# Splitting the weights piece by piece between the steps of the first rounds

## The edit

Each piece becomes a step of its own. A new table `SPLITS` names, for each of the 27 pieces, the step behind which ScalarE and VectorE do it. Pieces 0 to 8 (layer 0) stay together, on ScalarE behind the exponentials and on VectorE behind the mask of round 0. Pieces 9 to 17 (layer 1) go behind projection steps of round 0's batch, pieces 18 to 26 (q, k, v) behind steps of round 1. TensorE waits before `a_proj.0`, `a_proj.2` and `a_proj.4` of round 0 for three pieces more each time (`s_split`), and for whole groups before the first `b_proj.0` and `q.0`. The constants go on VectorE behind `turn_x.2` of round 0. The transfers of the last nine pieces are issued in round 1 ahead of the other loads of that round that come after `adj_in` for layer 1, no longer at its end.

```diff
@@ -68,6 +68,17 @@
         weights.6""",
     "pool": """
         q.0 c_sum.0 v.0 v.1 b_turn.0 q.2 b_apply.0 a_turn.0""",
+}
+
+SPLITS = {
+    "act": """
+        a_scores.0 a_scores.0 a_scores.0 a_scores.0 a_scores.0 a_scores.0 a_scores.0 a_scores.0 a_scores.0
+        a_proj.1 a_proj.1 a_proj.2 a_proj.2 a_proj.3 a_proj.3 a_proj.4 a_proj.4 a_proj.5
+        b_proj.0 b_proj.1 b_proj.2 b_proj.3 b_proj.4 b_proj.5 a_proj.1 a_proj.2 a_proj.3""",
+    "dve": """
+        a_mask.0 a_mask.0 a_mask.0 a_mask.0 a_mask.0 a_mask.0 a_mask.0 a_mask.0 a_mask.0
+        a_proj.1 a_proj.1 a_proj.1 a_proj.1 a_proj.4 a_proj.4 a_proj.4 a_proj.4 a_proj.5
+        b_turn.0 b_turn.0 b_proj.4 b_proj.5 b_proj.5 a_mask.0 a_proj.1 a_proj.4 a_proj.4""",
 }
 
 STAGE_D = ("c_sum", "c_stat", "c_norm", "c_apply", "c_store")
@@ -262,16 +273,21 @@
 
         def pipeline(eng, order, body):
 
-            firsts = (("a_proj", 0, 0), ("b_proj", 0, 1), ("q", 0, 2))
             latest = max(int(word.partition("-")[2] or 0) for word in ORDER[order].split())
+            anchors = SPLITS.get(order, "").split()
             for t in range(NB + 3 + latest):
-                todo = schedule(order, t, NB)
-                for n, step in enumerate(firsts):
-                    if step in todo:
-                        at = todo.index(step)
-                        todo = todo[:at] + [("split", n, t)] + todo[at:]
-                    elif t == n and order == "pool":
-                        todo = [("split", n, t)] + todo
+                todo = []
+                if order == "pool" and t < 3:
+                    todo.append(("split", t, t))
+                for name, k, at in schedule(order, t, NB):
+                    if order == "pe" and (name, k, at) in (("b_proj", 0, 1), ("q", 0, 2)):
+                        todo.append(("split", at, t))
+                    todo.append((name, k, at))
+                    if order == "dve" and (name, k, at) == ("turn_x", 2, 0):
+                        todo.append(("constants", 0, t))
+                    for piece, anchor in enumerate(anchors):
+                        if anchor == f"{name}.{k}" and at == (0, 0, 1)[piece // BATCH]:
+                            todo.append(("split", piece, t))
                 body(t, todo)
 
         block = ctx.enter_context(nc.Block())
@@ -311,6 +327,8 @@
                     else:
                         wait(sp, s_em, 2 * (layer_a(t - 1) + 1))
                     sp.dma_start(adj_in[:, :, :], adj_v[t - 1]).then_inc(s_adj["b"], 16)
+                if t == 1:
+                    load(2)
                 if in_c:
                     stack(t - 2, "k")
                 if in_b:
@@ -335,8 +353,9 @@
 
             def body_and_weights(t):
                 body(t)
-                for n in {0: (0, 1), 1: (2,)}.get(t, ()):
-                    load(n)
+                if t == 0:
+                    load(0)
+                    load(1)
 
             for t in range(NB + 2):
                 body_and_weights(t)
@@ -412,6 +431,8 @@
                     wait(pe, s_proj_rd, 4 * layer_a(t) - 1 + j)
                 if j == 0:
                     pe.wait_ge(s_tx_lo, NC * (t + 1))
+                if t == 0 and j % 2 == 0:
+                    pe.wait_ge(s_split, NC * (j // 2 + 1))
                 projection(layer_a(t), 0, hT_ac, j)
 
             def b_proj(t, j):
@@ -534,13 +555,13 @@
             for row, v in ((v_bias, bv), (g2_row, ln_w[1, :]), (b2_row, ln_b[1, :]), (beta_col, beta)):
                 act.dma_start(row[:, :], v.partition_broadcast(P)).then_inc(s_const, 16)
 
-            def split(_t, n):
-
-                act.wait_ge(s_stage[n], 16 * BATCH)
+            def split(_t, piece):
+
+                n, k = piece // BATCH, piece % BATCH
+                if k == 0:
+                    act.wait_ge(s_stage[n], 16 * BATCH)
                 w = (w_graph[0], w_graph[1], w_qkv)[n]
-                for k in range(BATCH):
-                    nc.scalar.activation(w[0][:, k % NC, k // NC, :], staging[(BATCH * n + k) % len(staging)], ACT.Copy
-                                         ).then_inc(s_w_hi, 1)
+                nc.scalar.activation(w[0][:, k % NC, k // NC, :], staging[piece % len(staging)], ACT.Copy).then_inc(s_w_hi, 1)
 
             def turn_x(t, k):
                 act.wait_ge(s_tx_pe, NC * t + k + 1)
@@ -670,7 +691,7 @@
                 mark(ins)
                 settle()
 
-            def constants():
+            def constants(_t, _k):
 
                 dve.wait_ge(s_pool_c, 6)
                 for e, col in eps_col.items():
@@ -686,17 +707,16 @@
                                           bias_rows[32:32 + LAYERS, m, :], ALU.subtract))
                 link(ve.tensor_scalar(beta_col[:, :], beta_col[:, :], 1.0 / SCALE, None, ALU.mult))
 
-            def split(_t, n):
-
-                if n == 0:
-                    constants()
+            def split(_t, piece):
+
+                n, k = piece // BATCH, piece % BATCH
                 w = (w_graph[0], w_graph[1], w_qkv)[n]
-                for k in range(BATCH):
-                    dve.wait_ge(s_w_hi, BATCH * n + k + 1)
-                    ve.tensor_tensor(w[1][:, k % NC, k // NC, :], staging[(BATCH * n + k) % len(staging)],
-                                     w[0][:, k % NC, k // NC, :], ALU.subtract).then_inc(s_split, 1)
-                dve.wait_ge(s_split, BATCH * (n + 1))
-                dve.sem_inc(s_setup, 1)
+                dve.wait_ge(s_w_hi, piece + 1)
+                ve.tensor_tensor(w[1][:, k % NC, k // NC, :], staging[piece % len(staging)],
+                                 w[0][:, k % NC, k // NC, :], ALU.subtract).then_inc(s_split, 1)
+                if k == BATCH - 1:
+                    dve.wait_ge(s_split, piece + 1)
+                    dve.sem_inc(s_setup, 1)
 
             def turn_x(t, k):
                 dve.wait_ge(s_tx_hi, NC * t + k + 1)
@@ -882,7 +902,7 @@
                 graph_mask(layer_b(t), "b", 16 * t)
 
             steps = {
-                "split": split, "turn_x": turn_x, "turn_h": turn_h, "turn_y": turn_y,
+                "split": split, "constants": constants, "turn_x": turn_x, "turn_h": turn_h, "turn_y": turn_y,
                 "a_scores": lambda t, k: graph_scores(layer_a(t)), "b_scores": lambda t, k: graph_scores(layer_b(t)),
                 "a_mask": a_mask, "b_mask": b_mask,
                 "a_proj": lambda t, k: projection(layer_a(t), k), "b_proj": lambda t, k: projection(layer_b(t), k),
```

## What the kernel has to compute

```python
def layer(h, params):                     # graph layer, run twice (LAYERS = 2), D = 384, S = 256, batch 32
    wl, b_l, ws, b_s, wr, b_r, g, beta = params
    a = softmax(einsum('bid,bjd->bij', h, h) / sqrt(D))
    delta = a * adjacency_matrix
    attn = delta / (sum(delta, -1) + 1e-10)
    hl, hs, hr = h @ wl.T + b_l, h @ ws.T + b_s, h @ wr.T + b_r
    ctx = (attn * upper) @ hl + diagonal(attn)[..., None] * hs + (attn * lower) @ hr
    return relu((ctx - mean(ctx)) / sqrt(var(ctx) + 1e-12) * g + beta)

y = layernorm(x + layer(layer(x)))
q, k, v = split_heads(y @ Wq + bq), split_heads(y @ Wk + bk), split_heads(y @ Wv + bv)   # 12 heads of 32
scores = where(adj > 0, q @ k.T / sqrt(32) + beta * adj, -9e15)
out = layernorm(y + merge_heads(softmax(scores) @ v))
```

## Where the time went without the edit

| | |
|---|---|
| median of 3 runs | 1994.43 us (1994.0 to 1995.43) |
| the profiled execution | 1997.11 us, span 1995.4 us |
| busy: PE / PEld / DVE / ACT / POOL | 94% / 91% / 81% / 63% / 38% |
| granted TensorE clock, mean | 0.97 |
| chain that ended last | PE 79%, DVE 15%, issue 2%, ACT 2% |

### Profiler output for the unedited kernel

How to read it: one execution, slowest core, us unless ns; L and a number is a source line. 1 busy time by engine, 2 the same in 40 slices (tenths; PEclk the granted TensorE clock), 3 DMA queues, 4 the chain that set the end, 5 groups by cost and what they waited for, 6 DMA issues and landing times.

```text
span 1995.4 us, 43610 instructions
## 1 busy us (share of the span) xinstructions
PE 1871.1 (94%) x14656; PEld 1806.1 (91%) x14656; DVE 1625.2 (81%) x5318; ACT 1262.6 (63%) x3612; POOL 754.4 (38%) x778
## 2 busy tenths in 40 slices
PE   4789999999999999999999999999999999999965
PEld 4779999999999999999999999999999999999954
DVE  3458888888888888888888888888888888888864
ACT  2346666666676666667666666766666676666644
POOL 1123343434334343433434343344434434443430
PEclk8789999999999999999999999999999999999975
DMA  3122223333222333322233332223233222333220
GB/s 110 56 72 67 66 63 83 85 84 83 67 65 63 84 84 85 83 67 68 59 85 82 84 86 66 61 65 88 80 83 88 64 61 67 88 81 83 81 48 16
DMA packets 144548, 147.18 MB, mean 74 GB/s; under 512 B 17596, under 2 KB 144328, under 8 KB 144328
## 3 DMA queue, kind: packets, MB, share of 16 engines
q1 hardware_dynamic: 133424, 131.20, 24.7%
q10 hardware_dynamic: 10904, 13.20, 1.8%
HBM read 56.25 MB, written 12.58 MB: 34 GB/s over the span
## 4 chain that ended last, share of the span: by engine, by line
PE 79%; DVE 15%; issue 2%; ACT 2%; SPq 0%; ACTq 0%; POOL 0%; DMA 0%; POOLq 0%; DVEq 0%
PE bank_w L349 41%; PE bank_m L349 10%; PE bank_u L349 7%; PE bank_p L490 7%; PE bank_o L349 5%; PE bank_s L349 4%; DVE pT_lo L843 2%; DVE normed L795 2%; DVE masked L837 2%; DVE normed L781 2%; DVE stats_y L798 2%; PE bank_t L366 1%; PE bank_u L429 1%; PE bank_t L356 1%; PE bank_t L377 1%
## 5 line engine op out<-in xcount | busy, mean ns | idle before, releaser
L635 ACT ACTIVATE prob<-masked,hmin 128x256 f32<-128x256 f32 x768 | 383.8, 503 | 73.5 <-DVE hmin L837 66.5
L837 DVE CUSTOM_DVE_ANT_0 masked<-bank_s,bias_adj 128x256 f32<-128x256 f32 x768 | 292.5, 419 | 71.9 <-PE bank_s L349 67.4
L642 ACT ACTIVATE pT_hi<-bank_p 128x512 f16<-128x512 f32 x384 | 227.8, 593 | 97.4 <-PE bank_p L490 79.0
L843 DVE TENSOR_TENSOR pT_lo<-bank_p,pT_hi 128x512 f16<-128x512 f32 x384 | 262.6, 684 | 13.8 <-ACT pT_hi L642 11.9
L490 PE MATMUL bank_p<-ident,prob 128*128 128x128 f32 x1536 | 242.8, 282 | 23.3 <-DVE pT_lo L843 22.7
L584 ACT ACTIVATE hlrh<-bank_w 128x384 fp32r<-128x384 f32 x256 | 120.7, 483 | 174.8 <-PE bank_w L349 174.8
L935 POOL TENSOR_SCALAR v_rest<-adj_in 128x512 f32<-128x512 f32 x32 | 61.8, 1930 | 412.1 <-issue 397.2
L349 PE MATMUL bank_w<-w_graph0h,hT_ach 128*128 128x384 f32 x576 | 203.7, 354 | 12.3 <-DVEq L699 12.3
L490 PEld LDWEIGHTS bank_p<-ident,prob 128*128 128x128 f32 x1536 | 178.2, 144 | 36.4 <-issue 29.6
L349 PE MATMUL bank_w<-w_graph1h,hT_bh 128*128 128x384 f32 x576 | 201.6, 350 | 5.3 <-DVEq L699 5.3
L742 DVE TENSOR_TENSOR hlrl<-bank_w,hlrh 128x384 fp32r<-128x384 f32 x256 | 141.5, 553 | 69.2 <-ACT hlrh L584 69.2
(11 more groups left out here) (200 smaller groups left out, 5879.7 us busy)
## 6 DMA issues: line engine op xcount, KB each, us to landing
x_in<-in_x SPq DMA_DIRECT2D x64, 384.0 KB, 3.2
adj_in<-in_adj SPq DMA_DIRECT2D x96, 256.0 KB, 3.3
q_st<-qk_hi SPq DMA_DIRECT2D x256, 96.0 KB, 2.2
k_st<-qk_hi SPq DMA_DIRECT2D x256, 96.0 KB, 2.3
q_st<-qk_lo SPq DMA_DIRECT2D x128, 96.0 KB, 2.2
k_st<-qk_lo SPq DMA_DIRECT2D x128, 96.0 KB, 2.2
out<-result ACTq DMA_DIRECT2D x32, 384.0 KB, 2.5
prob<-in_L_gnn_Wl SPq DMA_DIRECT2D x2, 192.0 KB, 3.8
```

The source lines that it names most:

```text
L635: nc.scalar.activation(prob[:, h % 2, i, :], masked[:, i, :], ACT.Exp, bias=hmin[:, i, h:h + 1], scale=-1.0, accum_out=hsum[:, i, h:h + 1] ...
L642: nc.scalar.activation(pT_hi[:, h % 2, :, :].rearrange("p j i -> p (j i)"), bank_p[:, :], ACT.Copy).then_inc(s_pt_hi, 1)
L837: ve.tensor_tensor_reduce(masked[:, i, :], bank_s[:, i * S:(i + 1) * S], bias_adj[:, i, :], -SCALE, BIG, ALU.add, ALU.min, hmin[:, i, h:h ...
L843: ve.tensor_tensor(pT_lo[:, h % 2, :, :].rearrange("p j i -> p (j i)"), bank_p[:, :], pT_hi[:, h % 2, :, :].rearrange("p j i -> p (j i)"), ...
```

## A guess before measuring

TensorE was taken to set the pace, standing idle for split weights in the first three rounds. Gains of 6 + 6 + 4.5 = 16.5 us gave a forecast of 1978 us, range 1973.5 to 1983.

## Timing with the edit

Change in run time: -0.76%.

The changed kernel takes 1979.97 us, median of 4 runs (1977.81 to 1981.72), against 1994.93 us for the kernel before (1994.0 to 1996.54, 4 runs): a ratio of 0.9924, 95% interval 0.9906 to 0.9941, so 15.0 us less. The profiled execution took 1980.52 us with a span of 1978.8 us, 16.6 us less than the span before; that one belongs to an execution of 1997.11 us, which is above all four timed ones, so the pair of spans shows the gain on the large side. The forecast was 1978 us.

The account below looks back on a forecast made before the run.

Parts of the forecast that it names:

- nothing is removed but waits: Whole change: no work is removed, only pieces and constants move; 23.7 us of TensorE idle stood in the first three rounds.
- the gain is made before the steady part: First three rounds: all three gains, 16.5 us in sum, come ahead of the TensorE-bound steady part, which should only shift.
- The first gap: TensorE's 12.3 us idle before layer 0's first projection: 7.4 us won, less 0.5 to 2.2; gain about 6.
- the constants' delay: VectorE, round 0: constants wait for transfers until about 14 us, pushing the scores' maximum back by 0.5 to 2.2 us.
- The gain from waiting for three pieces instead of nine: Before layer 0's first projection: TensorE needs three pieces, not nine, worth 6 x 0.48 us.
- The second gap: Before layer 1's first projection: 5.3 us idle goes, less 0.7 for pieces; gain about 6 with the clock.
- The clock returns earlier behind the second gap: Layer 1's projections: without the idle, the clock is back one projection earlier, worth 1 to 2 us.
- The third gap: Idle before the first q projection: 6.1 us, less 1.4 and 0.3 for pieces; gain about 4.5.
- up to 1 us of clock: The q matmuls behind the third gap may get a better clock, up to 1 us.
- The pieces in round 1: Moved q, k, v pieces: 1.4 us for three on the chain to y, and 0.3 elsewhere.
- The strongest way to the other side: First three rounds: 18 pieces without slack cost 17 us against 11.4 of idle; about 2000 us; slower, chance 0.01.

## Looking back

### Why the prediction was right, and where its steps were off

The main cause of the 15 us is that TensorE stands still less in the first three rounds, where it sets the pace. Its three waits for split weights (rounded parts and rests, 27 pieces) took 12.3, 5.3 and 6.0 us and take 8.4, 0 and 0 now: 15.1 us less idle. Two further terms nearly cancel: 5.2 us from matmuls that no longer run at the half clock behind an idle stretch, and 4.6 us for pieces that now stand on the chain. With the pieces of layer 1 put back in a row ahead of their first projection the kernel took 1985.36 us, with those of q, k and v 1982.37 us, with the constants and the wait for all nine pieces of layer 0 as before 1983.95 us, against 1979.97 us for the change and 1994.93 before.

- **That nothing is removed but waits, and that the gain is made before the steady part.** Right. The lead of the changed kernel over the one before is 16.0 us at the first scores of attention and 16.6 us at the end of the profiled executions, and between them it stays within 14.5 and 16.4 us.
- **The first gap gives 6 us: 7.4 less 0.5 to 2.2 for the constants.** It gave 4.1. The mis-sized term is the constants' delay. I took the transfers to be done at about 14 us, from the end of the DMA traffic before; the constants' wait ended at 15.20 us, when a transfer of 0.5 KB landed 8.34 us after its issue. Thus the maximum of the scores went from 15.68 to 18.98 us, 3.3 us later. Part of this is the execution: in three other kernels with the constants in the same place the last transfer landed at 14.05, 14.89 and 14.92 us, and in the earliest of them the maximum started at 17.83, inside the forecast delay. With only the constants put back the first projection started 1.5 us later, and when they waited for nothing but their own transfers, with beta fetched ahead of three larger rows, it started at 21.44 us instead of 23.84. The gain from waiting for three pieces instead of nine, 2.9 us in the forecast, held: nine pieces took 4.32 us, three 1.51, and with the constants put back, but three pieces waited for, the first projection started at 25.33 us, where the kernel before has 27.93. The page DMA: Bandwidth & Descriptors of the Trainium skill, section Queues, rings and completion order, says that on each DMA engine the descriptors of a ring are taken in order; the trace agrees, as beta, the transfer of 0.5 KB, issued last and behind three rows of 192 KB each, landed at 15.20 us, and with beta ahead of them it was the last of the rows that landed at 15.3. VectorE's wait of 2.9 us went because the rows were also counted apart; the order alone would have left it.
- **The second gap gives 5.3 us, less 0.7 for pieces ahead of the first mix.** Right: no idle is left before layer 1's first projection, and the first mix of round 0 lost 0.7 us of lead (4.1 to 3.4).
- **The clock returns earlier behind the second gap, 1 to 2 us.** The mechanism was right, the size too low for this pair of traces. From the first projection of layer 1 to its third, 7.02 us passed before and 4.39 pass now: 2.6 us. With only this gap put back the same stretch took 5.69 us, 1.3 more, which is inside the range: how much the clock takes behind the same idle is not settled to better than that. The proof that it is the clock and not the order of work is a pair of kernels with the same wait in them: with TensorE idle in it the ten matmuls behind took 3.46 us at a granted clock of 0.54; with 36 unread matmuls in the wait they took 2.02 us and the clock was 1.00, the higher of its two levels, 2.4 GHz.
- **The third gap gives 6.1 us, and up to 1 us of clock.** The idle went from 6.0 us to nothing, and the 27 matmuls of the first three q projections from 6.12 to 3.51 us: 2.6 us, not 1. With only this gap put back they took 4.82 us, so that the clock's part was 1.3 us there.
- **The pieces in round 1 cost 1.7 us, 0.3 and 1.4.** Too low. They cost 0.85 us of lead ahead of the next batch's scores, 2.40 up to the write of y, and 0.67 from there to the first q projection, 3.9 in all. I counted three pieces of VectorE's time at 0.48 us each; but the stretch from the second mix to y took 14.82 us, against 12.64 with the pieces of q, k and v in a row. Four pieces run in that stretch, three of them on the chain. Two that overlapped GpSimd operations, one on the chain and one beside it, took 1.08 and 1.01 us instead of 0.55; the GpSimd operations beside them took 1.11 instead of 0.73 us and 1.30 instead of 0.98, and the latter is on the chain. TensorE then stood idle for 3.4 instead of 1.7 us before y is transposed, and the granted clock over the matmuls that follow was 0.62 instead of 0.80.
- **The strongest way to the other side, pieces that find no slack.** It came true in part: about 4.6 us of cost for both groups, against 11.3 us of idle that they removed.

The terms sum to 4.1 - 0.7 + 5.3 + 2.6 - 3.9 + 6.0 + 2.6 = 16.0 us, against 16.5 forecast. That the total came so near is in part luck, as errors of opposite sign met: 1.9 us too much at the first gap and 2.2 too little cost of the pieces, against 3.7 us too little for the clock (the sum had some 1.4 us for it at the second gap and 0.1 at the third, and the pair of traces shows 5.2). The timed medians say 15.0 us, the profiled pair 16.6; the four executions of the changed kernel differ by 3.9 us, those of others by up to 5.7, so no finer account than this stands.

### What to carry to other kernels

Work done once, such as splitting or casting weights, belongs in the slack of engines that do not set the pace, and the waiting engine should wait for the part it needs next and not for the group: three pieces instead of nine was the larger part of what the first gap gave (2.6 of 4.1 us). Before an operation is moved forward on an engine that works in order, look at what it waits for, since everything behind it will wait too. And when a gap of TensorE is priced, add the slow matmuls behind it, 1.3 to 2.6 us here for a gap of 5 to 6 us, and ask what the work moved out of it does to the chain where it lands.

### What the runs showed of the hardware

- The price of the clock behind nearly the same idle was not the same in two kernels. Behind a wait of 5.3 us layer 1's first twenty projection matmuls, with the transposes between them, took 7.02 us in the kernel before (granted clock 0.56) and 5.69 us with layer 1's pieces in a row (0.72); they took 3.98 to 4.55 us in the six kernels where no idle was ahead of them or the wait was filled. In the execution with the constants put back, the two mixes of round 0 took 2.89 and 3.23 us; they take 1.82 to 1.85 in the others. The page TensorE: Matmul & The Clock Gate of the Trainium skill, section What's actually happening, has two levels, 1.2 and 2.4 GHz, and says that one kernel has a different number of slow matmuls from run to run. The traces here are in keeping with it, but each is of another kernel, so none shows it for one kernel alone.
- The two queues at the start: 0.5 KB took 8.34 us to land behind 576 KB of its own queue, with the weights in flight on the other; in three other kernels with the same order it took 6.96, 7.82 and 8.17 us.
- Two of the pieces on VectorE, subtractions of 128x384 that take 0.55 us elsewhere, took 1.01 and 1.08 us where they overlapped GpSimd operations, and these took 0.32 and 0.38 us longer too. The first of the two took 1.00 to 1.02 us in all six kernels that have it there. The kernel with the pieces of q, k and v in a row, which has none there, shows the same GpSimd operations at 0.98 and 0.73 us. Why they slow each other was not tried.
- The copies of k that feed the attention's first scores (`k_st`) have little slack: with q, k and v's pieces in a row those scores waited 0.5 us for them, with layer 0 as before 1.2 us, and not at all in the changed kernel. The line of TensorE's waits in the kernel with layer 1's pieces in a row and TensorE kept busy in its wait:

```profile
PE bank_s L370 <- DMA k_st<-qk_lo: 1.5, 1, 1.5
```

With layer 0 as before, the next two writes of y are then 5.4 us behind the changed kernel's, where the first was 4.3 behind; at the end it is 4.4. Why the last eight issues took 6.79 us in the execution of that line and 5.1 in the two others was not tried.
